# Two 3 MB transfers per expert, and the first expert's weights loaded during the attention

### What is the reference?

```python
x = x + cross_attention(context, layernorm(x), ...)          # q from x, k and v from context and x
t = layernorm(x)
probs = softmax(t @ gate_w)
weights, indices = top_k(probs, 2); weights = weights / weights.sum(-1)
for i in range(8):
    wi = where(indices == i, weights, 0).sum(-1)
    h = silu(t @ w1[i]) * (t @ w3[i])                         # 256 -> 1024
    out = out + (h @ w2[i]) * wi
x = x + out
```

### Which lines change?

Each expert's high and low halves are now one transfer of 3 MB each, and the second doesn't wait for the first; before there were twelve of 512 KB, at most two under way. The weights of value, query and key move to the start of the memory that the attention frees, so that the first expert's half of W lies exactly over them. The first expert is loaded when the last query and key projections are done, ahead of the sixth raw piece of the last expert in the same queue, where before it was loaded after the last store.

```diff
--- before.py
+++ after.py
@@ -67,7 +67,7 @@
     assert E == B and TILES % 2 == 0 and QC == 2 and DC == 2 and KC == 3 and PAIRS == 8
     PIECES = 6
     PW = DC * F // 2
-    EXPERT_LOADED = 16 * PIECES
+    EXPERT_LOADED = 16
     PIECE_STEPS = (3, 5, 6, 7, 8, 9)
     LAST_PIECE_STEPS = (3, 4, 5, 6, 7, 8)
     ROW = D + 2
@@ -135,12 +135,12 @@
 
 
         attn = ExitStack()
+        wv_s = sb("wv_s", [P, 2, DC, INNER], fp32r, attn)
+        wq_s = sb("wq_s", [P, 2, DC, INNER], fp32r, attn)
+        wk_s = sb("wk_s", [P, 2, DC, INNER], fp32r, attn)
         stage = sb("stage", [P, 4, 2048], fp32, attn)
         raw = stage[:, 0, :].rearrange("p (n w) -> p n w", n=2)
         split = stage[:, 1, :].bitcast(fp32r).rearrange("p (a w) -> p a w", a=2)
-        wk_s = sb("wk_s", [P, 2, DC, INNER], fp32r, attn)
-        wq_s = sb("wq_s", [P, 2, DC, INNER], fp32r, attn)
-        wv_s = sb("wv_s", [P, 2, DC, INNER], fp32r, attn)
         wo_s = sb("wo_s", [P, 2, PAIRS, D], fp32r, attn)
         qT = sb("qT", [P, 2, 2, NQ], fp32r, attn)
         kT = sb("kT", [P, 2, 2, NKV], fp32r, attn)
@@ -249,6 +249,7 @@
             return found
 
         NEXT = final_items(8)[1]
+        LAST_QK = max(n for q in range(3, PAIRS) for n, _, what, _ in sum(final_items(q)[0], []) if what in ("q", "k")) + 1
         LAST_ROUTING = [(NEXT + n, (NEXT + n) % 2, what, B - 1)
                         for n, what in enumerate([("g", B - 1), ("l", B - 1), ("r", 2)])]
 
@@ -362,11 +363,13 @@
                 sp.sem_inc(turns_taken, 1)
                 sp.dma_start(*raw_piece(e, n)).then_inc(raw_loaded[n % 2], 16)
 
-            def through_dram(e):
+            def through_dram(e, before_last=None):
 
 
                 sp.dma_start(xs_tiles[:, bass.ds(e * REGION, REGION), :], filler_rows(REGION)).then_inc(xs_filled, 16)
                 for n in range(PIECES):
+                    if n == PIECES - 2 and before_last:
+                        before_last()
                     if n < PIECES - 1:
                         load_raw(e, n + 1)
                     elif not (isinstance(e, int) and e == E - 1):
@@ -377,13 +380,11 @@
                                  split.bitcast(fp32)).then_inc(split_stored, 16)
 
             def load_expert(e, par):
-                for n in range(PIECES):
-                    for a in range(2):
-
-                        wait(sp, weights_loaded[a], 16 * (e * PIECES + n))
-                        sp.sem_inc(turns_taken, 1)
-                        cols = slice(n * PW, (n + 1) * PW)
-                        sp.dma_start(W[:, par, a, cols].bitcast(fp32), w_dram[e, a, :, cols]).then_inc(weights_loaded[a], 16)
+                for a in range(2):
+                    wait(sp, weights_loaded[a], EXPERT_LOADED * e)
+                    sp.sem_inc(turns_taken, 1)
+                for a in range(2):
+                    sp.dma_start(W[:, par, a, :].bitcast(fp32), w_dram[e, a, :, :]).then_inc(weights_loaded[a], EXPERT_LOADED)
 
             sp.wait_ge(consts, 1)
             load_xin(0)
@@ -412,13 +413,16 @@
             through_dram(B - 2)
             store_x1(B - 2)
             load_xres(B - 1)
-            through_dram(B - 1)
+
+            def load_first_expert():
+                sp.wait_ge(proj_done, LAST_QK)
+                load_expert(0, 0)
+
+            through_dram(B - 1, load_first_expert)
             store_x1(B - 1)
 
 
             sp.wait_ge(split_stored, 16 * PIECES * E)
-            sp.wait_ge(proj_done, NEXT)
-            load_expert(0, 0)
             sp.wait_ge(wout_done, 1 + B * PAIRS)
             load_expert(1, 1)
             sp.wait_ge(routed, 1)
```

### What does the profiler show before the change?

One profiled execution on the slowest core, in us unless ns is written; L12 is line 12 of the kernel. 1 busy time (PEld: TensorE's weight loads), 2 busy tenths in 40 slices (PEclk: granted clock), 3 DMA queues, 4 the chain that ended last, 5 costly groups with the idle time before them and its releaser, 6 DMA issues.

```text
span 1187.4 us, 24246 instructions
## 1 busy us (share of the span) xinstructions
PE 1088.1 (92%) x6624; PEld 918.8 (77%) x6625; DVE 660.0 (56%) x1618; ACT 567.6 (48%) x1346; POOL 489.4 (41%) x615
## 2 busy tenths in 40 slices
PE   3999999999999999999999996179999999999994
PEld 2787887887887888878878885068888888888884
DVE  5666666766666766766766666524333343343331
ACT  4566666666666667666666543022222222222221
POOL 5355564564564565564665437601111111111111
PEclk9999999999999999999999987579999999999998
DMA  5514344353353444434534634973765575363113
GB/s 179 150 55 143 128 155 159 110 190 124 135 183 106 155 163 140 152 132 159 170 124 130 198 109 151 299 243 83 218 185 171 152 231 166 98 200 70 27 23 84
DMA packets 82629, 173.70 MB, mean 146 GB/s; under 512 B 6984, under 2 KB 52104, under 8 KB 82568
## 3 DMA queue, kind: packets, MB, share of 16 engines
q1 hardware_dynamic: 68152, 157.51, 40.9%
q0 software_dynamic: 7296, 9.47, 4.6%
q10 hardware_dynamic: 7152, 6.35, 1.9%
HBM read 92.26 MB, written 83.15 MB: 148 GB/s over the span
## 4 chain that ended last, share of the span: by engine, by line
PE 84%; DMA 4%; ACT 4%; DVE 4%; issue 3%; ACTq 0%; POOLq 0%; DVEq 0%; SPq 0%; POOL 0%
PE bank L196 70%; PE bank L1205 9%; DMA W<-split_weights 4%; PE bank L1310 3%; DVE xin L842 1%; ACT probs L677 1%; ACT stage L653 1%; PE bank L1288 1%; ACT oT L690 1%; DMA stage<-in_L_xattn_Wkv 1%; ACT probsT L670 0%; PE bank L1153 0%; DMA split_weights<-stage 0%; DVE probsT L965 0%; ACT kT L629 0%
## 5 line engine op out<-in xcount | busy, mean ns | idle before, releaser
L546 POOL TENSOR_TENSOR probs<-probs,rinv 128x376 f32<-128x376 f32 x256 | 202.8, 813 | 266.9 <-DVE rinv L950 266.7
L196 PE MATMUL bank<-W,xgT 128*128 x960 | 236.1, 401 | 11.3 <-issue 9.0
L196 PEld LDWEIGHTS bank<-W,xgT 128*128 128x128 f32 x960 | 179.1, 190 | 53.7 <-issue 13.3
L602 POOL DMA_INDIRECT x_scratch<-y_sb,y_row x40 | 62.3, 1558 | 348.2 <-DVE y_sb L1104 348.2
L196 PE MATMUL bank<-kT,qT 64*128 64x376 f32 x768 | 201.6, 369 | 2.9 <-ACT probs L677 2.9
L677 ACT ACTIVATE probs<-bank,negmax 128x376 f32<-128x376 f32 x256 | 146.7, 573 | 50.6 <-DVE negmax L959 39.9
L196 PE MATMUL bank<-probsT,v_s 128*128 128x256 f32 (+1 forms) x1152 | 166.0, 293 | 4.2 <-DVE probsT L965 4.2
L670 ACT ACTIVATE probsT<-bank 128x384 fp32r<-128x384 f32 x256 | 125.1, 489 | 91.6 <-PE bank L1205 89.9
L965 DVE TENSOR_TENSOR probsT<-bank,probsT 128x384 fp32r<-128x384 f32 x256 | 142.1, 555 | 44.6 <-ACT probsT L670 35.6
L196 PEld LDWEIGHTS bank<-probsT,v_s 128*128 128x128 f32 (+1 forms) x1152 | 153.7, 197 | 9.0 <-DVE probsT L965 3.0
L196 PEld LDWEIGHTS bank<-kT,qT 64*128 64x128 f32 x768 | 120.5, 186 | 42.8 <-issue 17.0
(11 more groups left out here) (149 smaller groups left out, 1296.4 us busy)
## 6 DMA issues: line engine op xcount, KB each, us to landing
split_weights<-stage SPq DMA_DIRECT2D x48, 1024.0 KB, 4.9
W<-split_weights SPq DMA_DIRECT2D x96, 512.0 KB, 4.6
stage<-in_L_ffn_w SPq DMA_DIRECT2D x48, 512.0 KB, 5.9
slot_rows<-filler SPq DMA_DIRECT2D x8, 2193.0 KB, 10.4
xg<-slot_rows ACTq DMA_DIRECT2D x40, 129.0 KB, 4.1
xin<-in_x SPq DMA_DIRECT2D x8, 256.0 KB, 3.5
stage<-in_L_xattn_Wkv SPq DMA_DIRECT2D x2, 1024.0 KB, 8.9
x<-in_x SPq DMA_DIRECT2D x8, 256.0 KB, 2.8
```

What stands on the lines that cost most here:

```text
L196: ins = nc.tensor.matmul(outp, stationary(a), moving(b), start=first and n == 0, stop=last and n == 2, **kw)
L546: nc.gpsimd.tensor_tensor(probs[:, j, 0:NKV], probs[:, j, 0:NKV], rinv[:, q % 2, j:j + 1].broadcast_to([P, NKV]), ALU.mult).then_inc(probs ...
L602: nc.gpsimd.indirect_dma_start(out=sum_dram, out_offset=bass.IndirectOffsetOnAxis(ap=y_row[:, par, :], axis=0), in_=y_sb[:, par, :], in_of ...
```

### How long did it take before?

| | before |
|---|---|
| three runs | 1198.55, 1209.47, 3537.74 us (median 1209.47) |
| span of the profiled execution | 1187.4 us |
| TensorE busy | 1088.1 us (92%) |
| VectorE, ScalarE, GpSimd busy | 660.0, 567.6, 489.4 us |
| moved by DMA | 173.70 MB, mean 146 GB/s |
| W<-split_weights | 96 transfers of 512 KB, median 4.6 us to landing |
| share of the chain that ended last: TensorE, DMA | 84%, 4% |
| idle of TensorE before the first slot rows | 20.64 us |

### What was predicted before the run?

Where the change acts, TensorE was taken to wait for the routing, not for weights. The terms 8 - 3 - 1 - 1.5 + 1 gave +3.5 us on 1204 us: predicted 1207 us, range 1193 to 1228.

### What happened to the run time?

Run time went up by 3.3%.

The kernel became slower. The median went to 1238.54 us (1236.97 to 1238.93, 4 runs); the kernel before has 1206.08 us over its 4 runs, one of which is the outlier of 3537.74 us. Over the undisturbed runs the ratio is 1.0332 with a 95% interval of 1.0286 to 1.0378. The two medians above give only 1.027, as the outlier shifts one of them; in 32 later runs, in two groups, the kernel before had medians of 1198.32 and 1196.76 us, which fit the ratio.

A forecast was written before the change was run, and what follows sets the result against it.

The forecast's parts named there:

- later experts have time to spare: Experts after the first: weight loads have slack, so their balance was put at plus 1 us.
- Hold-ups of slot loads: In every expert: large unserialised transfers delay slot loads and row additions; main reason for the 0.11 chance of slower by over 2%.
- The late last piece: Attention's end: last raw piece and preceding store queue behind 6.3 MB, so the routing may slip by about 8 us.
- The part hidden behind GpSimd's scatters: Before the first slots: 3 us of the routing's slip were estimated to be hidden by GpSimd's own scatters.
- the quicker slot load: First slot load after the routing: 1 to 2 us given back, entered in the sum as 1.5 us.
- The short wait of 0.98 us before the second tile: TensorE after the first slot rows arrive: taken as a wait for W, given back as 1 us.

### Why was the prediction wrong?

**The main cause.** The kernel took 3.3% longer because rows of 24 KB in transfers that are all issued at once hold up the small slot load (the next 128 token rows, 129 KB) issued right behind them in another queue. It landed after 13 us where TensorE leaves it 7.7 us, once for each expert load from the third on: six stalls, 32.0 us. While it was under way the DMA engines moved 138 of its packets beside 140 packets of weights, turn about, and each packet of weights was a row of 24 KB. With the same 3 MB transfers cut into rows of 4 KB the load landed in 7.5 to 8.0 us, two stalls of 0.34 and 0.46 us were left, and the ratio to the kernel before fell from 1.033 to 1.000. With the large transfers alone, and the first expert loaded late as before, the ratio was 1.039; with the early load alone 1.003. On top of the stalls TensorE was busy 14.9 us longer with the same matmuls, at a granted clock of 0.94 and not 0.98 of full speed. In the 8 us behind the first stall that clock was 0.74 of full speed, which is in part the lower of its two levels, 1.2 GHz and not 2.4; with twelve transfers of 512 KB issued at once, which has no stall there, it was 1.00 from 854 to 862.

**The step that failed.** The forecast said that later experts have time to spare and put their balance at +1 us. From the first slots to the end, that stretch grew by 37.4 us in the profiles. The term was wrong in two ways. First, it asked only when the weights must be there, and not what else is issued with them: the product that frees half of W also lets the slot load go, so every weight load starts about a microsecond ahead of the one small transfer that TensorE needs next. Hold-ups of slot loads were named, but only as the reason for a chance of 0.11 of slower by over 2%, and were never priced. The profile before had the price of a first step: its slot loads took 2.0 us alone and up to 7.0 us under 512 KB transfers, where TensorE takes them some 7.6 us after their issue. There was little over half a microsecond in hand.

Second, the experts had no time to spare. In the kernel before, TensorE idled at the first tile of a new expert, for instance in its timeline

```profile
858.07 5.86 PE L196 MATMUL bank<-W,xgT 128*128 x24 [1.77 <-issue]
```

The profile names no releaser ("issue"), but the last pair of that expert's transfers was issued near 854.2 and took 3.8 us, which is 858.0. The gaps at 898.01, 938.40 and 978.84 end in the same way, within 0.2 us of the landing of their expert's last transfers; the four make 8.3 us. The change does take them away: the DMA engines moved 367 GB/s from 839.7 to 854.0 under the third expert's load, against 229 GB/s from 827 to 858 before. The Trainium skill, "DMA: Bandwidth & Descriptors", section Bandwidth, advises to batch transfers to at least 1 MiB. The trace agrees in that the 3 MB transfers were quicker than pairs of 512 KB; but twelve transfers of 512 KB issued at once moved 339 GB/s from 833.7 to 850, so most of the gain came from having more under way, and the rate wasn't what TensorE waited for most.

**The late last piece: right, with some luck in the size.** The forecast priced the 6 MB ahead of the sixth raw piece at 8 us at the last x addition. TensorE's idle time there went from 5.83 to 13.91 us, 8.1 more, by the very wait that was named: the store of the fifth piece took 18.3 us and not 4.0 in the same queue. With the early load alone it was 4.9 us, and in the four other kernels that load the first expert early 6.2 to 9.7 us.

**The part hidden behind GpSimd's scatters, and the quicker slot load.** Forecast: 3 us hidden and 1 to 2 us gained. From the routing's last matmuls to the first slots TensorE waited 18.61 us and not 20.64, so the two together gave 2.0 us and not some 4.5. The early load saves more where the large transfers stay: with the first expert loaded late, that wait was 31.35 us.

**The short wait of 0.98 us before the second tile.** The forecast took it for a wait for weights, as the profile said, and counted it as gained. It was still 1.01 us, now with no weights under way, and 0.97 to 1.01 us in every kernel measured, so weights weren't its cause.

**The sum.** Forecast was +3.5 us. Its terms up to the first experts' tiles (8 late, 3 hidden, 1 and 1.5 given back) make +2.5 us, and in the changed kernel they came to 8.1 less 2.0, which is +6.1 us. With the early load alone the ratio was 1.0027, about 3 us, which can't be told from none. The loss lies in the term that was called +1 and measured +37.4 us.

### What carries over to other kernels?

A bulk transfer is judged by what is issued right behind it and not only by its own deadline: find the small transfer that the critical engine takes next, subtract the time of its issue from the time at which it is needed, and keep its landing under load below that. Cut the bulk transfer into short contiguous rows; here 4 KB rows kept most of the bandwidth (342 GB/s under 3 MB transfers, against 367 with 24 KB rows) and left 0.8 us of the 32.0 us of stalls. Twelve transfers of 512 KB with such rows, all issued at once, were the only form that was faster than the kernel before, by 0.6% (ratio 0.9942). To let only 3 MB of 24 KB rows stand in the queue helped in part: the stalls were 1.9 to 2.2 us and the kernel 1.6% slower than before. A stall costs more than its length where the engine comes back at a lower clock.

### What did the runs show of the hardware that I had not expected?

- A 129 KB load that starts behind bulk traffic in another queue is not delayed in proportion to the rows of the bulk. With 6 MB issued at once it landed in about 7.5 to 8.0, 10 and 13 us for rows of 4, 12 and 24 KB, and in 2.0 us with no other traffic. An estimate from these three points is 7 us plus 0.25 us for each KB of row.
- The part that grows with the row is turns. With 24 KB rows the DMA engines moved 140 packets of weights and 138 of the slot load in 8 us, one for one, and a row of weights took an engine 0.82 us there. The slot load's 128 rows are 8 for each of 16 engines, so 8 turns make 6.6 us, an estimate; measured were 9 us from its first packet (4.1 us after the issue) to its landing, with a third queue taking turns too. With 4 KB rows all its 144 packets moved within 4.4 us.
- The part that doesn't grow comes before the first packet: that moved 4.0 to 4.1, 3.5 to 3.7 and 3.0 to 3.8 us after the issue with rows of 24, 12 and 4 KB, and 0.9 us after it with no weights under way. Why these 3 us are there stays open.
- The Trainium skill, "DMA: Bandwidth & Descriptors", section Queues, rings and completion order, says that a DMA engine takes turns between queue rows a whole packet at a time, typically some 9 to 17 descriptors. Spread evenly over 16 engines, a 3 MB transfer of 128 rows is 8 rows each, so by that rule, as an estimate, one turn could be the whole transfer. The trace differs: the engines changed over after about one row of 24 KB (140 packets beside 138). With 3 MB and 24 KB rows in the queue the load landed in 9.5 to 9.8 us: 67 of its 144 packets had moved turn about when the weights ended near 847, and the other 77 moved in the 1.5 us after.
- Stalls of 2 us can be enough for a lower clock, but are not always. In the kernel with 12 KB rows a group of 24 matmuls that takes 5.85 us took 7.32 us behind a stall of 2.49 us, and the 2320 matmuls of the stretch were busy 395.1 us against 383.0 us in the kernel with twelve transfers at once. So its stretch was 23.5 us longer, of which the stalls themselves are 13.6. In the kernel before, the group behind a gap of 2.42 us took 5.86 us; with the early load alone, the one behind a gap of 2.22 us took 7.40 us. What decides between the two is not shown.
